# Attention: probability transposes of two row tiles together at the end of every second step

**Trace summary.** One profiled execution on the slowest core, in us unless ns is written; L12 is line 12 of the kernel. 1 busy time (PEld: TensorE's weight loads), 2 busy tenths in 40 slices (PEclk: granted clock), 3 DMA queues, 4 the chain that ended last, 5 costly groups with the idle time before them and its releaser, 6 DMA issues. The chain is left out here.

```text
span 865.0 us, 15585 instructions
## 1 busy us (share of the span) xinstructions
PE 793.8 (92%) x5055; PEld 707.0 (82%) x5055; DVE 719.6 (83%) x1584; ACT 456.9 (53%) x949; POOL 351.7 (41%) x404
## 2 busy tenths in 40 slices
PE   4898999999777999999999999998967899999995
PEld 3675888888666888998899879988845899999995
DVE  5776698888888999999999999999967688888882
ACT  2112422222125766667666666666513578777772
POOL 2201122212335655666555565564101354444433
PEclk9998999999978999999999999999975799999998
DMA  6001011111010010000100100000034778798822
GB/s 241 1 0 37 20 37 55 41 49 36 1 49 1 26 49 2 1 7 24 46 2 1 43 2 1 1 1 1 2 117 166 239 213 226 204 252 217 225 46 25
DMA packets 24247, 58.55 MB, mean 68 GB/s; under 512 B 5161, under 2 KB 11569, under 8 KB 23665
## 3 DMA queue, kind: packets, MB, share of 16 engines
q1 hardware_dynamic: 18128, 48.75, 16.9%
q0 software_dynamic: 5760, 7.87, 5.7%
q10 hardware_dynamic: 288, 1.05, 0.4%
HBM read 51.63 MB, written 6.03 MB: 67 GB/s over the span
## 5 line engine op out<-in xcount | busy, mean ns | idle before, releaser
L1030 ACT ACTIVATE PT_hi<-bank 128x384 fp32r<-128x384 f32 (+1 forms) x128 | 69.9, 546 | 96.2 <-PE bank L1133 96.2
L1285 DVE CUSTOM_DVE_ANT_0 minus_scores<-bank,above,r 128x384 f32<-128x384 f32 (+1 forms) x128 | 86.7, 678 | 7.0 <-POOL r L950 5.7
L1022 ACT ACTIVATE probs<-minus_scores,minus_highest 128x384 f32<-128x384 f32 (+1 forms) x128 | 85.5, 668 | 8.8 <-DVE minus_highest L1285 8.8
L1570 POOL DMA_INDIRECT out_x<-d_y_rows,d_scatter_index x30 | 50.8, 1693 | 91.5 <-DVE d_y_rows L1787 86.9
L1294 DVE TENSOR_TENSOR PT_lo<-bank,PT_hi 128x384 fp32r<-128x384 f32 (+1 forms) x128 | 79.0, 618 | 6.0 <-ACT PT_hi L1030 5.9
L1768 DVE TENSOR_TENSOR d_w_lo<-d_w_raw,d_w_hi 128x1024 fp32r<-128x1024 f32 x60 | 73.4, 1226 | 7.6 <-ACT d_w_hi L1599 6.9
L941 POOL TENSOR_TENSOR squares<-q_rows 128x512 f32<-128x512 f32 x32 | 33.8, 1057 | 99.6 <-ACT kv_rows L992 98.1
L88 PE MATMUL bank<-d_hT_of_slot_hi,d_w_lo 128*128 128x256 f32 x240 | 69.8, 291 | 2.4 <-DVE d_hT_of_slot_lo L1778 2.4
L1133 PE MATMUL bank<-ident,probs 128*128 128x128 f32 x448 | 69.8, 272 | 2.0 <-DVE PT_lo L1294 2.0
L89 PE MATMUL bank<-d_hT_of_slot_lo,d_w_hi 128*128 128x256 f32 x240 | 68.7, 286 | 0.0
L90 PE MATMUL bank<-d_hT_of_slot_hi,d_w_hi 128*128 128x256 f32 x240 | 68.5, 286 | 0.0
(11 more groups left out here) (265 smaller groups left out, 2737.3 us busy)
## 6 DMA issues: line engine op xcount, KB each, us to landing
d_w_raw<-in_wd SPq DMA_DIRECT2D x60, 512.0 KB, 4.7
b_w_raw<-in_wb SPq DMA_DIRECT2D x17, 384.0 KB, 3.0
c_w_raw<-in_wqkv SPq DMA_DIRECT2D x4, 1024.0 KB, 4.8
c_wo_raw<-in_wo SPq DMA_DIRECT2D x4, 512.0 KB, 3.5
ctxT_raw<-in_ctxT ACTq DMA_DIRECT2D x2, 512.0 KB, 7.0
x<-in_x SPq DMA_DIRECT2D x2, 512.0 KB, 7.1
h_rows<-h SPq DMA_DIRECT2D x2, 512.0 KB, 5.4
out_x<-x SPq DMA_DIRECT2D x1, 1024.0 KB, 8.4
```

Source lines behind the costliest of these rows:

```text
L1022: act.activation(probs[:, slot, 0:keys], minus_scores[:, slot, 0:keys], ACT.Exp, bias=minus_highest[:, slot:slot + 1], scale=-1.0, accum_o ...
L1030: act.activation(PT[0][:, n // 4, 0:kt, n // 2 % 2, j * P:j * P + P], banks[2 + j][:, 0:kt * P].rearrange("p (k n) -> p k n", k=kt), ACT.C ...
L1285: v.tensor_tensor_reduce(minus_scores[:, slot, 0:keys], banks[slot][:, 0:keys], weights.above[:, KEYS - keys:], r[:, b % 4, n % 2, n // 2: ...
L1570: p.indirect_dma_start(out=out, in_=y[:, i % 2, t, :], in_offset=None, compute_op=ALU.add, out_offset=bass.IndirectOffsetOnAxis(ap=scatter ...
```

**Starting point.**

| what | value |
|---|---|
| time, median of 3 runs | 866.73 us (863.71 to 868.48) |
| time of the profiled execution | 866.76 us |
| its span | 865.0 us |
| PE busy in the span | 793.8 us (92%) |
| DVE busy | 719.6 us (83%) |
| ACT busy | 456.9 us (53%) |
| POOL busy | 351.7 us (41%) |
| PE, DVE, ACT busy between 440 and 480 us | 40.00, 37.40, 27.36 of 40 us, granted clock 1.00 |
| waits of PE between 280 and 640 us | OT_lo 7.5 us, x 3.0 us, PT_lo 1.6 us |

**Reference program.**

```python
scores = jnp.einsum('blhd,bmhd->bhlm', q, k_full) * scale + mask
probs = jax.nn.softmax(scores, axis=-1)
out = jnp.einsum('bhlm,bmhd->blhd', probs, v_full)
out = out.reshape(B, L, NUM_HEADS * HEAD_DIM)
return out @ wo
```

**Change tried.** TensorE transposes the probabilities of units n - 1 and n one after the other at the end of each odd step n; the transposes at the end of even steps are gone. ScalarE does PT_hi of the even unit at the beginning of the odd step and PT_hi of the odd unit at its end. VectorE does PT_lo of both units in the next even step, one ahead of the row maximum and one behind it. Amounts and banks stay the same.

```diff
--- before.py
+++ after.py
@@ -1043,6 +1043,8 @@
             exp(0, 0, 0)
 
             def step(g, b, n, kv):
+                if n % 2 and lies(g):
+                    pT_hi(g, n - 1)
                 ahead(exp, g, b, n + 1)
                 if is_step(g, n, 9):
                     next_norm.scalar_hi(act, 0)
@@ -1068,7 +1070,7 @@
                     copy(g + 2, 1)
                     if b == 1 and lies(g + 3):
                         split_hi(kv + 1, 0)
-                if lies(g):
+                if n % 2 and lies(g):
                     pT_hi(g, n)
             heads(step)
 
@@ -1207,7 +1209,8 @@
                     ahead(scores, g, b, n + 2)
                 if n == 7 and lies(g - 1):
                     project_out(g - 1, before, 2)
-                if lies(g):
+                if n % 2 and lies(g):
+                    turn_p(g, n - 1)
                     turn_p(g, n)
                 if n == 4 and lies(g + 1):
                     turn_qk(g + 1, 1, g * 2 + 5 if lies(g + 2) else g * 2 + 4)
@@ -1341,11 +1344,12 @@
             row_max(0, 0, 1)
 
             def step(g, b, n, kv):
-                if n and lies(g):
-                    pT_lo(g, n - 1)
-                if n == 0 and lies(g - 1):
-                    pT_lo(g - 1, UNITS - 1)
+                done, m = (g, n - 2) if n else (g - 1, UNITS - 2)
+                if n % 2 == 0 and lies(done):
+                    pT_lo(done, m)
                 ahead(row_max, g, b, n + 2)
+                if n % 2 == 0 and lies(done):
+                    pT_lo(done, m + 1)
                 if is_step(g, n, 5):
                     v.wait_ge(s["out_added"], (GROUPS - 2) * REP * 2)
                     next_norm.vector_moments(v, 0)
```

**Outcome.** New time over old: 1.1254, so slower.

The kernel takes 976.17 us (973.67 to 978.1), against 867.61 us before on the same chip: 1.1254 times as long, interval 1.1237 to 1.127.

The account below looks back on a forecast made before the run. TensorE was taken to set the attention's pace, with VectorE nearly as full. Waits of 4 us in each of about 31 halves put 125 us on the path, fewer switches returning two or three: 990 us, 8 in 10 between 935 and 1045.

Parts of the forecast that it names:

- this cause: Attention, ScalarE: odd-step work queues behind PT_hi of the even unit, sliding by nearly a TensorE step, though TensorE wants it at once.
- TensorE paces the stretch: Attention: TensorE busy nearly throughout at full clock, half a group taking 11.66 us; VectorE nearly as full, so lost time shows.
- The wait of the q and k transposes on the copies: After steps 3 and 7, TensorE waits about 1.7 us for ScalarE to copy projected rows out of the banks.
- The chain from the start of the paired transposes to those of q and k: After steps 3 and 7: transposes 0.6, PT_hi 0.55, exp 0.67, two copies of 0.60; 3.0 us against 0.96 us before.
- The wait of the projection on qT_lo: After steps 1 and 5, TensorE's projection waits about 1.3 us for the lo part of transposed q.
- The chain from the paired transposes to the projection: After steps 1 and 5: 0.6 + 0.55 + 0.67 + 0.6 (qT_hi) + about 0.7 (qT_lo); 3.1 us against 1.67 us before.
- the 0.3 us of the second transposes: TensorE, after steps 3 and 7: the second unit's transposes run ahead of the qk transposes, counted in reaching about 1.7 us.
- The wait on OT_lo: Before the values product: OT_hi behind PT_hi and another exp, OT_lo behind two PT_lo and a row maximum; about 1 us more.
- the three waits: TensorE's waits for the copies, qT_lo and OT_lo: about 1.7, 1.3 and 1 us, together 4 us in each of about 31 halves.
- The clock: Attention: idle time may lower TensorE's clock a little more; no size in us given.
- Fewer switches to transposes give back two or three us: TensorE, attention: pairing the transposes means fewer switches to them, which gives back two or three us.

**Why the prediction was right, and which terms were off.**

**The outcome and its main cause.** The kernel went from 867.61 to 976.17 us (1.1254, 1.1237 to 1.127) because ScalarE's work of the odd steps came to stand behind a PT_hi that waits for transposes now done at the end of TensorE's step. This work is the copies of the projected rows (q_rows, kv_rows) in steps 3 and 7 and the hi parts of the transposed q and k and of V in steps 1 and 5; TensorE wants its results at once. With that work alone put ahead of PT_hi, and the pairing kept, the kernel took 905.15 us: 71 of the 109 us. With that work alone put behind PT_hi in the kernel before, and nothing paired, it took 941.23 us: 74 us more. The prediction named this cause. OT_hi, the copy of the attention output that also came to stand behind those waits, is the next part: with it and its lo part OT_lo (on VectorE) put ahead as well, the kernel took 886.93 us, 18 us less.

**The queue runs in order.** In the kernel after, a copy that starts at 506.69 us takes out a projection that had ended by 503.6 us, while ScalarE sat idle for 5.37 us, up to 505.70, before the PT_hi ahead of it. The Trainium skill's page "TensorE: Matmul & The Clock Gate", section "Architectural detail: the array is 16× 32×32, not 1× 128×128", says that ScalarE and VectorE are strict FIFO. By that rule a ready copy cannot pass a PT_hi that waits, and the trace agrees.

**TensorE paces the stretch: right.** It was idle for 15 of 371 us before and for 102 of 479 us after, while the busy time of VectorE hardly moved (345.87 and 345.14 us).

**The wait of the q and k transposes on the copies, put at 1.7 us in each of 31 halves of a group, 53 us: it measured 1.3 us in 28, 37.1 us in all.** The chain from the start of the paired transposes to those of q and k was put at 3.0 us and measured 2.73 us: consecutive ScalarE instructions start before the one ahead has ended (PT_hi at 505.70 for 0.49 us, exp at 506.09), so that adding whole durations makes a chain too long.

**The wait of the projection on qT_lo, put at 1.3 us, 40 us in all: it measured 1.4 us** (35.7 us in 26 waits between 280 and 740 us). The chain from the paired transposes to the projection was put at 3.1 us and measured 3.24 us, though the same overlap shortens it. One step had been left out: VectorE starts qT_lo only when kT_hi, which follows qT_hi on ScalarE, is done too. It starts 0.89 us after qT_hi does, at 514.19 against 513.30, where the sum had 0.60 us; and the projection then starts 0.84 us after qT_lo, for which 0.7 us were put. The predicted wait also does not quite follow from its terms: 3.1 less 1.67 us is 1.4 us, and 1.1 us once the 0.3 us of the second transposes are taken off, as they were for the first wait. That the wait came out right is errors that cancel.

**The wait on OT_lo, put at about 1 us a half, 31 us in all: the most mis-sized term.** It measured 13.8 us in 31 waits, 0.45 us each, and 7.5 us of such waits stood there before, so that it grew by 6 us. The term was added to the first as if both were served one after the other. A likely reason for its size is that TensorE's wait for the copies gives ScalarE time to get on toward OT_hi: with the copies alone put ahead, the waits on OT_lo grew to 30.1 us and the kernel gained only 8 us (968.34 us).

**A term that was missing: the start-up after each wait.** The same matmuls count as 22 us more busy time in the stretch. About 0.17 us at each wait is the overlap of two matmuls that is lost; at some 70 more waits than before that is an estimated 12 us. The lower clock is the rest or a part of it. That the total of 990 us came within 14 us of the measured time is in part luck: the three waits were put some 45 us too high together, and these 22 us, with 4 us more of waits on x, the residual to which VectorE adds the projected output, offset more than half of it.

**The clock: right in kind.** The prediction allowed a little; the granted clock of the stretch fell from 1.00 to 0.98.

**"Fewer switches to transposes give back two or three us": not measured by itself.** No run isolates it. The kernel with the odd-step work and OT both ahead kept the pairing and still took 886.93 us, so whatever the pairing gives, it does not cover what it costs.

**What stays open.** In the kernel with the odd-step work and OT both ahead, the last stage begins 20 us later than before; 11 of them are idle time of TensorE and 9 are busy time. Its waits are 9.8 us on PT_lo, the values product starting each time 0.10 to 0.12 us after the PT_lo of the odd unit, the second of two bunched on VectorE; 9.8 us on x instead of 3.0; and 5.1 us on the copies, where before the largest were 7.5 us on OT_lo. Three of the waits on x are of 2.3 us; at the one that ends at 516.19, VectorE had itself waited 2.25 us for a part of the next weights that ScalarE splits behind a PT_hi and an exp. No run moved these away one by one. How the 9 us divide between the clock and the lost overlap was not tried either.

**What to carry to other kernels.**

When one instruction of an engine that runs in order is made to wait for a later event, price everything behind it in that engine's program and not that instruction: look for ready work there that the bounding engine wants next, and put it ahead of the wait. An engine at 53% busy is no cushion; here ScalarE had 234 us of idle time in front of one group of instructions while TensorE waited for what stood behind it. And waits on one path overlap: removing one of the two largest may only uncover the next, so try first what feeds several of them (here putting the hi parts of the transposed q and k ahead gave 54 us, and the copies of the projected rows 8 us).

**What the runs showed of the hardware that was not expected.**

The granted clock dropped in stretches in which the kernel before held 1.00. In the kernel with the odd-step work and OT ahead, a stretch of 40 us shows 0.91 at 35.87 us of busy TensorE; the kernel before shows 1.00 there at 38.48 us:

```profile
400.00:440.00 40.00, 35.87 (x209) 31.72 (x210) 33.65 (x78) 23.83 (x58) 20.59 (x27) 0.91 0.08 27
```

This is a mix of the two levels, 2.4 and 1.2 GHz. Cut finer, the clock is 1.00 up to 416 us and 0.50 from 417 to 423 us. It fell toward the end of a wait of TensorE of 2.27 us. A wait of 2.27 us also ended at 316.52 us and one of 2.29 us at 516.19 us; each was followed by one of 1.27 us, and the clock stands at 0.50 from 319 to 324 and from 519 to 522 us.

```profile
416.63 0.58 PE L88 MATMUL bank<-c_wo_hi,OT_lo 128*128 128x256 f32 x1 [2.27 <-DVE x L1309]
417.00:423.00 6.00, 5.40 (x20) 4.47 (x19) 5.96 (x14) 1.17 (x5) 0.69 (x3) 0.50 0.29 83
```

The waits ahead of it do not settle alone whether the clock falls. In the kernel after, TensorE was busy for 2.51 us between 322 and 327 us and for 2.53 us between 446 and 451 us, and the waits were nearly the same: 1.28, 1.36 and 1.32 us, ending at 322.90, 325.80 and 328.09 us, and 1.28, 1.35 and 1.31 us, ending at 446.12, 449.02 and 451.31 us. In the first place the clock had fallen to 0.50 by 328 us; in the second it kept 1.00, as it did in the whole stretch from 440 to 480 us, in which TensorE was busy for only 30.62 us:

```profile
322.00:327.00 5.00, 2.51 (x15) 1.86 (x15) 3.27 (x7) 4.32 (x8) 4.17 (x4) 1.00 0.00 0
328.00:332.00 4.00, 3.91 (x12) 3.25 (x13) 1.80 (x3) 0.33 (x1) 2.00 (x4) 0.50 0.41 111
446.00:451.00 5.00, 2.53 (x15) 1.87 (x15) 4.04 (x8) 3.54 (x6) 4.95 (x5) 1.00 0.00 0
451.00:455.00 4.00, 3.62 (x19) 2.85 (x19) 2.02 (x4) 1.69 (x5) 2.23 (x4) 1.00 0.32 80
440.00:480.00 40.00, 30.62 (x196) 26.23 (x195) 29.85 (x70) 19.79 (x47) 17.59 (x22) 1.00 0.08 27
```

What decides between the two is open.
